# Selective scan of a decoder block: two state buffers, the input product moved ahead of the state product, VectorE's drains replaced by signals of the operations

### Which function is being tuned?

```python
def _L0_attn_ref(x, ...):
    ...
    xs = x * sel[:, None, :]
    delta = jax.nn.softplus(xs @ delta_W.T + delta_b + dt_bias)
    Bm = xs @ B_W.T + B_b
    Cm = xs @ C_W.T + C_b
    A = -jnp.exp(A_log)
    A_d = jnp.exp(A[None, None] * delta[..., None])
    factor = jnp.where(jnp.abs(A)[None, None] < 1e-06, delta[..., None], (A_d - 1.0) / A[None, None])
    B_d = factor * Bm[:, :, None, :]

    def step(h, inputs):
        Ad_t, Bd_t, x_t, C_t = inputs
        h = Ad_t * h + Bd_t * x_t[..., None]
        y = jnp.einsum('bdn,bn->bd', h, C_t)
        return (h, y)
    ...
```

### Which lines change?

`h` gets a second buffer, chosen by the state's parity. The scan and the state product signal on completion of the operation itself; their drains are gone. The state product waits for the scan through a semaphore, and the input product of two steps ahead is issued between the two.

```diff
-        h = ph.sb("h", [D, CH])
+        h = ph.sb("h", [D, 2, CH])
...
             def scan(c, n):
                 dve.wait_ge(drive_done, c * N + (n + 3))
                 dve.wait_ge(reset_done, c * N + (n + 1))
-                dve.tensor_tensor_scan(h[:, :], decay[:, n % 2], drive[:, n % 2], 0.0, ALU.mult, ALU.add)
-                dve.drain().then_inc(scanned, 1)
+                dve.tensor_tensor_scan(h[:, n % 2], decay[:, n % 2], drive[:, n % 2], 0.0, ALU.mult, ALU.add)\
+                   .then_inc(scanned, 1)
 
             def weigh_state(c, n):
                 dve.wait_ge(y_added, c * N + (n + 1))
                 dve.wait_ge(c_ready, c * N + (n + 1))
-                dve.tensor_tensor(hc[:, n % 2], pc[:, :], h[:, :], ALU.mult)
-                dve.drain().then_inc(hc_done, 1)
+                dve.wait_ge(scanned, c * N + (n + 3))
+                dve.tensor_tensor(hc[:, n % 2], pc[:, :], h[:, n % 2], ALU.mult).then_inc(hc_done, 1)
...
                 for n in range(N):
                     scan(c, n)
-                    weigh_state(c, n)
                     if not (last and n >= N - 2):
                         weigh_input(*ahead(c, n, 2))
+                    weigh_state(c, n)
```

### What does the profiler show before the change?

How to read it: one execution, slowest core, us unless ns; L and a number is a source line. 1 busy time by engine, 2 the same in 40 slices (tenths; PEclk the granted TensorE clock), 3 DMA queues, 4 the chain that set the end, 5 groups by cost and what they waited for, 6 DMA issues and landing times. The chain is left out here.

```text
span 4416.7 us, 72223 instructions
## 1 busy us (share of the span) xinstructions
PE 3661.1 (83%) x22760; PEld 2239.7 (51%) x22761; DVE 3385.3 (77%) x5182; ACT 2631.9 (60%) x4943; POOL 1429.2 (32%) x1094
## 2 busy tenths in 40 slices
PE   3798989577859968999999999999999997593279
PEld 1233333356539954555555555555555554383268
DVE  7899999766433426899999999999999997676723
ACT  3567666334316746777777777777777774350045
POOL 4477777645570022112112111210211200152633
PEclk9899999865769977888888888888888898655589
DMA  1000000324112220000000000000000000421222
GB/s 47 0 0 0 0 0 0 122 76 133 56 60 65 67 71 5 6 10 11 7 10 11 10 6 11 11 8 9 11 10 6 11 3 30 149 62 38 90 82 67
DMA packets 172662, 151.58 MB, mean 34 GB/s; under 512 B 21834, under 2 KB 147547, under 8 KB 171876
## 3 DMA queue, kind: packets, MB, share of 16 engines
q1 hardware_dynamic: 158532, 117.77, 8.9%
q0 software_dynamic: 13824, 29.98, 2.3%
HBM read 88.47 MB, written 59.72 MB: 34 GB/s over the span
## 5 line engine op out<-in xcount | busy, mean ns | idle before, releaser
L2236 DVE COPY_PREDICATED at_tab<-at_bit,at_tab 128x1040 f32<-128x1040 int16 (+5 forms) x384 | 836.5, 2178 | 37.2
L477 POOL TENSOR_TENSOR sc_drive<-sc_num,sc_wx 128x1024 f32<-128x1024 f32 x128 | 459.2, 3588 | 178.2 <-DVE sc_wx L496 113.8
L1905 PE MATMUL at_pa<-at_qz,at_kf 32*128 32x512 f32 x512 | 310.3, 963 | 9.4 <-ACT at_th L2057 3.4
L501 DVE TENSOR_TENSOR_SCAN sc_h<-sc_decay,sc_drive 128x1024 f32<-128x1024 f32 x128 | 292.0, 2281 | 5.4 <-POOL sc_drive L477 5.4
L1845 POOL TENSOR_TENSOR at_xb<-at_x_in,at_bo 128x512 f32<-128x512 f32 x16 | 52.5, 3284 | 746.0 <-DVEq L2220 745.9
L2119 ACT ACTIVATE at_pr<-at_at,at_mx 128x128 f32<-128x128 f32 x1024 | 271.8, 416 | 31.4 <-DVEq L2226 24.5
L2072 ACT ACTIVATE at_vint<-at_pa,at_cols 128x512 int32<-128x512 f32 x256 | 176.1, 688 | 181.4 <-PE at_pa L1914 181.3
L1831 POOL DMA_INDIRECT at_yt<-ys,at_from_row x136 | 259.1, 1905 | 60.4 <-issue 60.4
L1914 PEld LDWEIGHTS at_pa<-at_tri,at_th 128*128 128x128 f32 x2048 | 247.4, 194 | 47.2 <-issue 29.7
L1587 ACT ACTIVATE f_hid<-f_pf,f_ws 128x128 f32<-128x128 f32 x840 | 240.8, 369 | 46.2 <-PE f_pf L1540 45.7
L1943 PE MATMUL at_at<-at_over,all_ident 128*128 128x512 f32 x512 | 262.2, 594 | 5.9 <-DVEq L2254 5.9
(11 more groups left out here) (342 smaller groups left out, 8165.5 us busy)
## 6 DMA issues: line engine op xcount, KB each, us to landing
x<-m_x_in SPq DMA_DIRECT2D x48, 256.0 KB, 2.4
m_x_in<-x SPq DMA_DIRECT2D x48, 256.0 KB, 3.4
f_xr<-xs SPq DMA_DIRECT2D x76, 129.0 KB, 2.1
f_xr<-xs SPq DMA_DIRECT2D x140, 64.0 KB, 1.8
ys<-f_yo SPq DMA_DIRECT2D x136, 64.0 KB, 1.6
r_x_in<-x SPq DMA_DIRECT2D x32, 256.0 KB, 2.7
W_wt<-in_l0f_cat SPq DMA_DIRECT2D x1, 4624.0 KB, 16.9
W_wt<-in_l1f_cat SPq DMA_DIRECT2D x1, 4624.0 KB, 15.8
```

What stands on the lines that cost most here:

```text
L477: pool.tensor_tensor(drive[:, s], num[:, s], wx[:, s], ALU.mult).then_inc(drive_done, 1)
L501: dve.tensor_tensor_scan(h[:, :], decay[:, n % 2], drive[:, n % 2], 0.0, ALU.mult, ALU.add)
L1905: pe.matmul(pa[:, n % 2].rearrange("p (h q) -> p h q", h=HG), kf[own, c[2], tok_of(c)], qz[own, c[2], :, tok_of(c)], start=True, stop=True ...
L2236: dve.copy_predicated(tab[:, c, :, 0:n], bit[:, k % 2, :, 0:n], tab[:, c, :, 1 << k:W])
```

### How fast was the old version?

| what | value |
|---|---|
| median of 3 runs | 4415.19 us (4414.93 to 4417.44) |
| profiled execution | 4418.76 us, span 4416.7 us |
| first and last scan start | 165.3 and 809.3 us, 128 scans |
| VectorE: scan, input product, state product | 2281, 1225, 1225 ns, x128 each |
| GpSimd: drive, shortest / median / longest | 2357 / 3872 / 3989 ns, x128 |
| ScalarE: exponential into kin, decay, num | 1118, 1149, 1205 ns, x128 each |
| 300 to 500 us: VectorE, TensorE, GpSimd, ScalarE busy | 184.01, 177.59, 151.60, 139.13 of 200 us |
| granted TensorE clock, 170 to 800 us | 0.99 of full speed |

### What was expected?

VectorE with its two drains was taken as the limit, then the ring over kin at 4.67 to 4.75 us a step. About 120 steps, each 5.07 - 4.71 = 0.36 us shorter, give 43 us: 4372 us, range 4362 to 4389.

### What happened to the run time?

Change in run time: -0.73%.

| what | before | after |
|---|---|---|
| median of 4 runs each, taken together | 4416.31 us (4414.93 to 4422.89) | 4386.13 us (4380.37 to 4388.74) |
| ratio after to before | | 0.9927, 95% interval 0.991 to 0.9944 |
| span of the profiled execution | 4416.7 us | 4385.5 us |
| first to last start of the 128 scans | 165.3 to 809.3: 644.0 us | 164.6 to 777.0: 612.4 us |
| behind the last scan's start | 3607.4 us | 3608.5 us |

The kernel became faster by 0.7%, 30.2 us between the medians. The span fell by 31.2 us and the scan phase alone by 31.6 us, so all of it comes from where the change acts.

A forecast was written before the change was run, and what follows sets the result against it.

The forecast's parts named there:

- VectorE with its drains is the limit: Steady scan phase: VectorE bounds the 5.09 us step; two drain gaps, 0.44 us, go, and VectorE alone needs about 4.5 us.
- The next limit is the ring over kin: Loop of exponential, addition to kin, num and next exponential: left alone by the change, it sets a step of 4.67 to 4.75 us.
- TensorE's own 4.3 us of work a step: TensorE in a step: about 4.3 us of issue, and it gets its signals earlier.
- The saving in an ordinary step: About 120 steady steps, each shorter by 5.07 - 4.71 = 0.36 us, give 43 us.
- GpSimd's drive: its place: Starts about 1 us before the scan's end, takes 3.2 to 3.4 us, ends about 0.2 us before the scan needing it.
- The idea that it stands still under a scan: GpSimd's drive: 2.37 us alone, 3.93 us where its first 1.77 us lie under a scan.
- the feared slower case: Back-to-back products hold GpSimd still: drive 2.37 + 2.4 us, step about 5.13 us, kernel 4422 us; chance of slower 0.02.
- Chunk boundaries and the fill stay: Scan phase outside the steady steps: chunk boundaries and the fill stay as they are, adding nothing to the 43 us.

### Why was the prediction right, and where it missed?

**The outcome.** 4372 us were forecast with a range of 4362 to 4389, and a chance of 0.93 that the kernel gets faster; it took 4386.13 us against 4416.31. The direction is right and the time lies inside the range, near its slow end: about 30 us were gained and 43 forecast, because a loss at the starts of the chunks was put at nothing.

**VectorE with its drains is the limit: right, the gaps a little too large.** In a step VectorE makes the scan (`h`), the state product (`hc`) and the input product (`wx`), and a drain stood behind each of the first two. The main cause of the gain is that the two drains of VectorE are gone. Before the change VectorE filled the ordinary step of 5.02 us, 0.38 us of it in two gaps of 0.19 us behind the drained operations. The prediction had 0.44 us, from a step of 5.09 us that is the last of its chunk. With the drains put back alone, and two state buffers and the new order kept, the kernel took 1.0012 times the time before (interval 1.0002 to 1.0021) and its usual step was 5.09 us. With the old order of VectorE's operations and no drains the scan phase, from the first scan's start to the last's, took 612.2 us, as long as with the new order (612.4), against 644.0 before. So the drains carry the gain, and moving the input product between scan and state product added nothing measurable. The second buffer was never left out alone.

**The next limit is the ring over kin: right.** The ring is ScalarE's exponential into the PSUM tile `kin`, TensorE's addition to it, ScalarE's num out of it, and the next exponential, which must wait for num as `kin` has one buffer. Its pace was read from the first steps of the kernel before, where it ran freely at 4.67 us, and a step of 4.67 to 4.75 us was forecast. The step after the change is 4.61 us in six chunks and 4.67 in the first and the last. With half of TensorE's addition to kin left out, the step fell to 4.48 us, close to the 4.5 us that were forecast for VectorE's own work. But VectorE is not alone there: a scan and the 2.17 us that GpSimd's drive still needs behind it take as long. That TensorE's own 4.3 us of work a step lie below the ring's 4.61 was forecast (about 4.3) and is read from the trace.

**The saving in an ordinary step: a little low.** The sum had 120 steps, each shorter by 5.07 - 4.71 = 0.36 us, 43 us. The trace has 119 steps that fell from 5.05 to 4.66 us on the mean, 0.38 us each and 45.5 us in all; both sizes had been put too high.

**GpSimd's drive: its place was wrong, without effect.** The drive, the product that the scan reads, was expected to start 1 us before a scan's end, to stand still until that end and to take 3.2 to 3.4 us. It starts at the scan's end, 0.17 us after num, and takes 2.37 us, so 0.03 us remain between it and the scan that needs it, not 0.2. The idea that it stands still under a scan held: the drives that began under a scan took 3.8 us in the kernel with the drains back as well as in the one with half the addition, and 2.15 to 2.17 of their 2.37 us of work came behind the scan's end. On this the Trainium skill, SBUF — State Buffer, section "Who interferes with whom", says that a VectorE instruction with two SBUF inputs contends with a GpSimd instruction that reads SBUF, and one with at most one SBUF input outside the 2-port modes does not. The traces agree: the scan reads two SBUF tensors and stretches the drive from 2.37 to 3.8 us, while both products read one of their inputs from PSUM and leave it at 2.37 us, even where they are back to back over its whole length. That is why the feared slower case, where the products hold GpSimd still for 2.4 us more and the kernel takes 4422 us, did not come. (Its step of 5.13 us does not follow from a drive of 2.37 + 2.4 = 4.77 us by anything that was given with it.)

**"Chunk boundaries and the fill stay": this step failed.** The sum put nothing for a change at the chunks' starts. But the long step of each of the 8 chunks grew, from 43.6 us together to 57.5, and gave back 13.9 of the 45.5 us. ScalarE's copy of the finished sum, 1.02 us, stands in the ring between num and the next exponential, and TensorE waits 1.79 us for it before it adds the next state. In the kernel before, the ring had 0.4 us of slack in every step and TensorE's wait for the copy was 0.96 us: in two of the six middle chunks the step was 5.02 us, no longer than the others, and in the four with a stretch of lower granted clock behind the wait it was 5.87 or 5.88. After the change the ring is the limit and has no slack, so the wait shows in full (a step of 6.36 us in place of 4.61). A stretch of lower granted clock (0.58 over 4 us in one of them) follows it in four of the six middle chunks again and adds 1.7 us there, where it had added 0.86. With nothing but the copy moved, into ScalarE's wait for TensorE's addition to `kin`, the scan phase was 18.8 us shorter, and the kernel took 0.9894 of the time before, where the changed kernel had taken 0.9927.

### What carries over to other kernels?

Once a change takes away the limit of a pipeline, the slack of the engine that was second is gone as well: look for every rare event in the new limit's ring (here one copy per chunk and the wait behind it) and price it in full. Here the pace of the second limit could be read from the first steps of the old trace, before the first limit held them back. The size of a gap, though, should be read from a step in the middle of a chunk: 0.38 us and not 0.44. Where an operation can signal by itself, ask what a drain for that purpose costs: here two of them took 0.38 us of each step on a full VectorE, while another order of its operations gained nothing.

### What did the runs show of the hardware?

- An explicit drain on VectorE left 0.19 us between a scan and the operation behind it. Behind a state product it left 0.19 us in ordinary steps of the kernel before, and 0.26 us at a chunk's end there and in the middle chunks of the kernel with the drains put back. What makes the difference stays open. Without one, independent operations overlap: the next starts 0.08 us before the end that the profile gives for the one before. With a wait on the signal of the scan, by the same engine, the next operation started 0.13 us behind the scan's end. The Trainium skill, VectorE: DVE Perf Modes, section "The DRAIN you can't avoid", says that the flush which follows every VectorE operation by itself, another thing than the explicit drain instruction here, does not make it safe to read back what the same engine wrote, and that a semaphore or one operation in between does. The kernel before had neither between the scan and the state product that reads it, only the explicit drain; the kernel after has both. No run had none of the three, so nothing here shows what the page says.
- A wait of 1.79 us of TensorE was followed by a granted clock of 0.58 over 4 us (3.23 us for the four matmuls that take 1.88 otherwise) in one chunk, and by no drop in another, where the clock stayed at 1.00 after a wait of the same 1.79 us. This makes the difference between the chunk starts of 8.06 and of 6.36 us. In the kernel before a wait of 0.95 us was followed by such a stretch too (2.97 us for these four matmuls), and one of 0.96 us in the next chunk was not (1.98 us). What decides between the two stays open.
- The last step of a middle chunk took 5.24 to 5.27 us in the kernel after (4.89 in the last of the six) and 4.69 us with the old order, though both end a loop in the same way. That the slack of 0.08 us per step in the latter takes up the loop's end is a reading, and no run was made for it.
